# New start addresses for the SBUF tiles of an S4D, attention and FFN kernel

**Trace summary.** How to read it: one execution, slowest core, us unless ns; L and a number is a source line. 1 busy time by engine, 2 the same in 40 slices (tenths; PEclk the granted TensorE clock), 3 DMA queues, 4 the chain that set the end, 5 groups by cost and what they waited for, 6 DMA issues and landing times.

```text
span 351.6 us, 6825 instructions; the slowest of 8 cores (350.1 to 351.6 us)
## 1 busy us (share of the span) xinstructions
PE 335.7 (95%) x2708; PEld 296.6 (84%) x2708; DVE 244.0 (69%) x396; ACT 210.9 (60%) x400; POOL 87.1 (25%) x105
## 2 busy tenths in 40 slices
PE   6797799999899999999999999999999999999996
PEld 5555578889899899899899889989989998788984
DVE  5986938656688378568838837856883867788913
ACT  3887358246787287458728728755872856767410
POOL 2685556102241042014004103201400412000000
PEclk9999789999999999999999999999999999999999
DMA  7950019985435834634653573573445343572203
GB/s 171 294 160 4 4 62 272 290 278 179 136 122 171 232 121 139 210 132 140 168 183 122 174 233 118 140 215 129 139 170 176 130 165 121 173 247 96 82 0 119
DMA packets 16719, 54.66 MB, mean 155 GB/s; under 512 B 2096, under 2 KB 3504, under 8 KB 16688
## 3 DMA queue, kind: packets, MB, share of 16 engines
q1 hardware_dynamic: 15872, 51.61, 46.9%
q0 software_dynamic: 816, 2.62, 2.4%
HBM read 51.08 MB, written 2.10 MB: 151 GB/s over the span
## 4 chain that ended last, share of the span: by engine, by line
PE 89%; DVE 5%; ACT 2%; DMA 2%; issue 1%; SPq 0%; DVEq 0%; POOL 0%
PE acc L966 13%; PE acc L968 13%; PE acc L967 13%; PE proj L968 11%; PE proj L966 11%; PE proj L967 11%; PE score L1087 4%; PE turn L1096 2%; DMA freqs<-in_freqs 2%; DVE lt L444 1%; PE turn L966 1%; PE turn L968 1%; PE turn L967 1%; ACT waves L605 1%; PE pair L730 1%; PE pair L651 1%
## 5 line engine op out<-in xcount | busy, mean ns | idle before, releaser
L1333 DVE TENSOR_TENSOR wl<-raw,wh 128x1024 fp32r<-128x1024 f32 x90 | 108.1, 1221 | 11.1 <-ACT wh L1171 11.0
L1171 ACT ACTIVATE wh<-raw 128x1024 fp32r<-128x1024 f32 x90 | 93.3, 1057 | 19.9 <-PE acc L968 17.6
L966 PE MATMUL proj<-xh,wh 128*128 128x256 f32 x336 | 97.0, 289 | 0.0
L968 PE MATMUL proj<-xh,wl 128*128 128x256 f32 x336 | 94.8, 282 | 0.0
L967 PE MATMUL proj<-xl,wh 128*128 128x256 f32 x336 | 94.6, 282 | 0.0
L966 PEld LDWEIGHTS proj<-xh,wh 128*128 128x128 f32 x336 | 63.4, 189 | 0.4
L967 PEld LDWEIGHTS proj<-xl,wh 128*128 128x128 f32 x336 | 63.3, 189 | 0.4
L968 PEld LDWEIGHTS proj<-xh,wl 128*128 128x128 f32 x336 | 63.2, 188 | 0.0
L1238 ACT ACTIVATE prob<-prob,stat 128x128 f32<-128x128 f32 x64 | 25.1, 393 | 53.9 <-DVE stat L1437 53.9
L966 PE MATMUL acc<-wh,oh 128*128 128x512 f32 x128 | 50.4, 394 | 0.0
L968 PE MATMUL acc<-wh,ol 128*128 128x512 f32 x128 | 50.0, 390 | 0.0
(11 more groups left out here) (223 smaller groups left out, 491.9 us busy)
## 6 DMA issues: line engine op xcount, KB each, us to landing
raw<-in_stream SPq DMA_DIRECT2D x92, 512.0 KB, 4.1
qsc<-qsc SPq DMA_DIRECT2D x4, 256.0 KB, 4.0
h_rows<-hx POOLq DMA_DIRECT2D x8, 128.0 KB, 5.7
h<-h_rows POOLq DMA_DIRECT2D x2, 512.0 KB, 10.7
out<-h SPq DMA_DIRECT2D x3, 256.0 KB, 2.6
bias<-in_bias POOLq DMA_DIRECT2D x1, 512.0 KB, 13.5
steps<-in_steps SPq DMA_DIRECT2D x1, 400.0 KB, 5.1
out<-h SPq DMA_DIRECT2D x2, 128.0 KB, 1.9
```

The source lines that it names most:

```text
L966: mm(out, wah, bh, start=start, stop=False)
L968: return mm(out, wal, bh, start=False, stop=stop)
L1171: nc.scalar.activation(dst, src, ACT.Copy).then_inc(done, 1)
L1333: v.tensor_tensor(dst, src, hi.bitcast(F32), ALU.subtract).then_inc(done, 1)
```

**Starting point.**

| | before |
|---|---|
| time, median of 3 runs | 353.91 us (353.63 to 354.43) |
| profiled execution, its own time | 353.44 us |
| its span, slowest of 8 cores | 351.6 us (350.1 to 351.6) |
| TensorE (PE) matmul busy | 335.7 us, 95% |
| matmuls into proj, 256 columns | 3 lines x 336 = 1008 |
| VectorE (DVE) busy | 244.0 us, 69% |
| ScalarE (ACT) busy | 210.9 us, 60% |
| GpSimd (POOL) busy | 87.1 us, 25% |
| granted TensorE clock, by core | 0.989 to 1.000 |
| DMA | 54.66 MB, mean 155 GB/s |

**Task.**

```python
h = s4d_kernel(log_dt, x, B, inv_A_real, A_imag, 1024)      # (16, 128, 1024), float32
# attention on layernorm(h): 32 query heads, 8 key/value heads of 128
q, k, v = ln(h) @ wq.T, ln(h) @ wk.T, ln(h) @ wv.T
q, k = rotary(q), rotary(k)
probs = softmax(scale * (q @ k.T) / sqrt(128) + causal)
h = h + (probs @ v) @ wo.T
# FFN on layernorm(h): one dense layer and 16 experts of rank 16
out = h + ln(h) @ W.T + bias + sum_e coeffs[e] * scales[e] * (ln(h) @ A[e].T) @ Bf[e].T
```

**Change tried.** Each tile that a helper allocates is rounded up to a multiple of 128 bytes per partition with a filler tile behind it; the size that is counted is the tile's own rounded up to 32 bytes. The tile `gap` is 64 bytes longer, so `wh` and `wl` behind it begin 64 bytes past a multiple of 128. No instruction is changed; only addresses are.

```diff
--- before.py
+++ after.py
@@ -58,6 +58,7 @@
 EARLY_SPLITS = 2
 WARM = (12, 11, 3, 3, 3, 2, 1, 3)
 GAP = 5824
+GRAIN, LINE, OFFSET = 32, 128, 64
 MAGIC = 12582912.0
 TWO_PI_LOW = 6.283185
 
@@ -104,19 +105,27 @@
     return FFN_CHUNK + a if a < 4 else LA_CHUNK + 2 + a - 4
 
 
+def placed(nc, ctx, name, shape, dt=F32):
+
+    t = ctx.enter_context(nc.sbuf_tensor(name, shape, dt))
+    size = -(-4 * math.prod(shape[1:]) // GRAIN) * GRAIN
+    if size % LINE:
+        ctx.enter_context(nc.sbuf_tensor(name + "_rest", [P, (LINE - size % LINE) // 4], F32))
+    return t
+
+
 class Kept:
 
 
     def __init__(self, nc, ctx):
-        def sb(name, shape):
-            return ctx.enter_context(nc.sbuf_tensor(name, shape, F32))
+        def sb(name, shape, dt=F32):
+            return placed(nc, ctx, name, shape, dt)
 
         def sem(name):
             return ctx.enter_context(nc.semaphore(name))
 
         self.h = sb("h", [P, BPC, D])
-        self.xh = ctx.enter_context(nc.sbuf_tensor("xh", [P, ND, TOK], F32R))
-        self.xl = ctx.enter_context(nc.sbuf_tensor("xl", [P, ND, TOK], F32R))
+        self.xh, self.xl = sb("xh", [P, ND, TOK], F32R), sb("xl", [P, ND, TOK], F32R)
         self.mean, self.ones = sb("mean", [P, BPC]), sb("ones", [P, P])
         self.raw = sb("raw", [P, NRAW, D])
         self.hx = sb("hx", [P, NCHK, CG * NP])
@@ -137,7 +146,7 @@
 
     raw, lora_w = kept.raw, kept.lora_w
     def sb(name, shape, dt=F32):
-        return early.enter_context(nc.sbuf_tensor(name, shape, dt))
+        return placed(nc, early, name, shape, dt)
 
     def sem(name):
         return ctx.enter_context(nc.semaphore(name))
@@ -158,7 +167,7 @@
     with ExitStack() as small:
 
         def ss(name, shape, dt=F32):
-            return small.enter_context(nc.sbuf_tensor(name, shape, dt))
+            return placed(nc, small, name, shape, dt)
 
         decays, freqs, bre_bim = ss("decays", [P, NQ + 1, N]), ss("freqs", [P, NQ + 1, N]), ss("bre_bim", [P, 2, N])
         steps = ss("steps", [P, STEP_COLS + P + NG])
@@ -818,7 +827,7 @@
     h, raw, raw_in, lora_w = kept.h, kept.raw, kept.raw_in, kept.lora_w
     cos, sin, mask, ident = kept.cos, kept.sin, kept.mask, kept.ident
     def sb(name, shape, dt=F32):
-        return ctx.enter_context(nc.sbuf_tensor(name, shape, dt))
+        return placed(nc, ctx, name, shape, dt)
 
     def sem(name):
         return ctx.enter_context(nc.semaphore(name))
@@ -845,7 +854,7 @@
     pth, ptl = sb("pth", [P, GQ * SEQ], F32R), sb("ptl", [P, GQ * SEQ], F32R)
     oh, ol = sb("oh", [P, 2, BPC, GQ * SEQ], F32R), sb("ol", [P, 2, BPC, GQ * SEQ], F32R)
 
-    sb("gap", [P, GAP])
+    ctx.enter_context(nc.sbuf_tensor("gap", [P, GAP + OFFSET // 4], F32))
     wh, wl = sb("wh", [P, NSPLIT, D], F32R), sb("wl", [P, NSPLIT, D], F32R)
     kept.wh, kept.wl = wh, wl
```

**Predicted.** TensorE was taken to set the end from about 50 us on. Of 1.5 us possible on the 192 acc products with xh/xl stationary, about 1 us was taken, giving 352.9 us, 8 times in 10 between 347.0 and 357.0.

**After the run.** Run time went down by 1.3%.

| | before | after |
|---|---|---|
| time, median of 5 runs | 353.94 us | 349.75 us (348.45 to 349.92) |
| ratio | | 0.9869, 95% interval 0.9849 to 0.9888 |
| profiled execution, its own time | 353.44 us | 349.83 us |
| its span, slowest of 8 cores | 351.6 us | 346.9 us (345.1 to 346.9) |
| first acc matmul to the last matmul | 296.2 us | 291.7 us |

The kernel is 1.3% faster. The two traces have the same 6825 instructions in the same amounts. 4.5 of the 4.7 us of span come from the part from the first acc matmul on, in which TensorE pauses for 1.6 us in all, before and after.

A forecast was written before the change was run, and what follows sets the result against it.

The forecast's parts named there:

- TensorE sets the end, and the splits of the weights are not the limit: From about 50 us on: wait chain 89% TensorE, VectorE busy 69%, ScalarE 60%; a faster weight split would hardly be seen.
- The term of the projections: 1008 products into proj: may gain or lose, 5 ns each would be 5 us; not counted in the sum.
- The products with xh/xl stationary: 192 acc products: pitch 234.3 ns might fall to 226.4, at most 1.5 us; about 1 us expected.
- The way to the slower side: 384 acc products with oh/ol stationary lose 7.9 ns each, 3.0 us, time 356.9 us; slower by over 0.2%: 0.23.
- The even start: Stationary tiles beginning at a multiple of 128 bytes make acc products slow: xh/xl before, oh/ol too after; 7.9 ns each.

**Why the prediction held its range and direction but missed the main term.**

The forecast was 352.9 us, between 347.0 and 357.0; the time is 349.75 us, 0.9869 of before. The range and the side were right. The gain was mis-sized, 1.0 us for 4.2 us, and mostly because of one step. With most of the gain from a term put at nothing, the right side (at a chance of 0.46) owes much to luck, and the range held by its width.

The pitches below are start to start, as means over the trace of the slowest core. A distance is the start of `wh` minus the start of the other operand's tile, modulo 256 bytes; `wl`, `xl` and `ol` lie like `wh`, `xh` and `oh`.

**TensorE sets the end, and the splits of the weights are not the limit: it fits.** The chain of waits is 89% TensorE before and 90% after. The splits on VectorE and ScalarE take 1220 and 1055 ns for 1221 and 1057, so no run tells what another rate of theirs would do.

**The term of the projections: the step that failed.** The prediction said that the 1008 products into proj (256 columns of `xh`/`xl` moving, `wh`/`wl` stationary) "may gain or lose as well, and 5 ns each would be 5 us", and put nothing for them into its sum. They are the main cause of the result: their mean pitch fell from 119.9 to 115.4 ns, which is 4.5 us, beside 4.2 us of measured gain. The change took the distance from `xh` to `wh` from 160 to 64. With `xh` and `xl` alone moved 64 bytes on, and `wh` and `wl` left where the change puts them modulo 256, the pitch was back at 119.5 ns, and the kernel took 352.5 us. With `wh` and `wl` alone moved from there to a distance of 0, `xh` left where it was, it was 119.8 ns, and the kernel took 353.5 us. So the gain hangs on how the moving operand (`xh`) and the stationary one (`wh`) lie to each other, and not on the place of either.

**The products with xh/xl stationary: right in size, wrong in reason.** The forecast took about 1 us of a possible 1.5; the pitch fell from 234.2 to 229.1 ns, which is 1.0 us. The suspected reason was that `xh` begins at an even place. But it still does, and with `wh` at distance 0 the pitch is 227.2 and 227.6 ns in two placements (both on a line of 128 bytes, or both 64 bytes past one).

**The way to the slower side: it exists, at a quarter of its size.** The products with `oh`/`ol` stationary were feared to lose 7.9 ns each, 3.0 us. They went from 227.6 to 229.5 ns, 0.7 us. Before, `oh` and `wh` both began 32 bytes past a multiple of 256, a distance of 0; now it is 64. With `wh` and `wl` alone moved by 32 bytes most of the loss came, 233.2 ns, and left a gain of 0.5% (352.6 us). The even start was again not the reason: with all these tiles on whole lines of 128 bytes the pitch was 227.7 ns.

**What stays open.** Why proj is best at a distance of 64 bytes and acc at 0 isn't shown, only that it is so among the distances tried. For acc the same move of `wh` changed the pitch by 5.6 ns with `oh` and by 0.9 with `xh`, so the two places don't simply add up; for proj that is not shown, since the placement that would tell (distance 64 with both operands moved) wasn't run. Two things don't fit a table of distances modulo 256 alone. The 24 products with `xah`/`xal` stationary had 232.4 to 233.7 ns in all runs, also with `wh` 128 bytes further on than after the change, where their distance is 64. And after the change a whole chunk (one slot of `wh`/`wl`, 24 of these products) runs into proj at either 113.3 to 114.5 or 117.7 to 117.8 ns; before, all chunks ran at 119.6 to 120.3. The rate goes mostly by the chunk's place in the attention step and not by its slot, the same in each step from the second on. But it isn't fixed by program and addresses either: in the same execution one core ran its first five chunks at 117.7 to 117.8 ns, the other seven at 113.3 to 114.5, all at a granted clock of 1.00, and that core's part from the first acc matmul to the last matmul is the longest, 292.4 us for 291.4 to 291.7. What sets it isn't shown. Periods longer than 256 bytes were not tried, nor were all distances.

The Trainium skill, "TensorE: Matmul & The Clock Gate", section "Step-by-step: what each phase is for", says that TensorE reads SBUF through two independent ports, one for the moving operand and one for the stationary one; and "SBUF — State Buffer", section "SBUF: two separate sides", that TensorE never waits on anyone. The second agrees with the pitch before, with `xh`/`xl` stationary: 234.2 ns where ScalarE and VectorE run and 234.1 where both are idle. With `xh` and `wh` at distance 0 the two were 228.1 and 226.7 ns, and whether the engines or the place in the program make that difference isn't shown. By the first one would not expect the placement of one operand to matter for the other. Here, with one and the same instruction stream, the pitch went from 227.6 to 233.2 ns by 32 bytes of distance between them, and the measurement decides. That it is the two reads that get in each other's way is not shown.

**What to carry to other kernels.**

Where TensorE is back to back and each matmul brings its own stationary operand, read the pitch from start to start, not the duration of a row, and compare products of one shape with different partner tiles: a difference as the 226.4 ns with `oh` and 234.3 ns with `xh` stationary in the kernel before may point to a placement that can be bettered without an instruction changed. Sweep the start of one tile in steps of 32 bytes over at least 256, and judge each kind of product by itself, since what served one (distance 64 into proj, 4.5 us won) cost another (acc with `oh`, 0.7 us lost). Moving or resizing a tile ahead can undo it when it shifts one operand and not the other: 64 bytes under `xh` cost 2.8 us here (352.5 for 349.75 us).

**What the runs showed of the hardware.**

The pitch of a matmul that reloads its stationary operand depends on how the two operands' starts in SBUF lie to each other, with the granted clock at 1.0 and no wait: 113.3 to 120.3 ns over a chunk for 256 moving columns, 226 to 234 ns for 512. At the level of 2.4 GHz, 113.3 and 120.0 ns are 272 and 288 columns, and 226.7 and 233.3 ns are 544 and 560; so these four rates lie 16, 32, 32 and 48 columns above the columns moved. Other measured rates (117.8, 229) lie between. The Trainium skill, "TensorE: Matmul & The Clock Gate", section "Back-to-back issue gap", gives N/2.4 + 2.5 ns for a single matmul's gap, an estimate by it of 109 and 216 ns; no stretch read here came that low.

The pattern does not repeat every 128 bytes: two placements of `wh` that differ by 128 bytes gave 229.5 and 233.4 ns with `oh`/`ol` stationary. And starts on whole lines of 128 bytes were no gain by themselves that is clear of the noise: with all of these tiles there the time was 0.9979 of before, an interval that holds 1. The same addresses don't always give the same rate: at the same five chunks of the kernel after, one core of eight ran at 117.7 ns and the others at 113.3 to 114.5.
